# Four graph layers on one core: the first layer's scatter and norm ahead of the node MLP, six edge chunks fetched ahead

### What is the reference?

```python
h = relu(layernorm(x));  x = x + L0(h, edge_index, edge_attr_2, ...)   # 100000 nodes x 16, 50000 edges
h = relu(layernorm(x));  x = x + L1(h, edge_index, ...)                # the change is between L0 and L1
h = relu(layernorm(x));  x = x + L2(h, edge_index, edge_type_8, ...)
h = relu(layernorm(x));  x = x + L3(h, edge_weight, src, dst)          # four propagation steps

def L0(x, (row, col), ...):
    msg = sum over 16 basis terms of t_k * (x[col] @ w_k)
    return segment_sum(msg, row)

def L1(x, (src, dst), ...):                    # hidden width 256
    h = relu(x @ pre_w1 + pre_b1) @ pre_w2 + pre_b2
    msg = relu(h[src] @ conv_w + conv_b)
    agg = segment_sum(msg, dst)
    return tanh(relu(concat(h, agg) @ post_w1 + post_b1) @ post_w2 + post_b2)
```

### What was edited?

The node MLP reads `h1` in place of `h0`. All seven turns of the scatter and the mend are issued in the first layer's phase; a norm phase of its own (the function that the second norm uses, 8 pieces) then makes `h1`; then the node MLP runs, without the norm's steps. Beside it GpSimd gathers `LEAD` = 6 edge chunks, from the start of the phase.

```diff
-AHEAD, LEAD, HELD = 6, 3, 1
+AHEAD, LEAD = 6, 6
...
-def node_mlp_phase(nc, s, w, first_table, add_table, table, out, tiles, edge_rows, beside):
+def node_mlp_phase(nc, s, w, table, out, tiles, edge_rows):
...
-        norm = NormSteps(ph, nc, s, PIECE, add_table, table)
...
-        src, dst = node_rows(first_table), node_rows(out)
-        beside(ph, block)
+        src, dst = node_rows(table), node_rows(out)
...
-                if 0 <= piece < PIECES and step < 2:
-                    norm.act(act, piece)[step]()
...
-                    for n, step in enumerate(norm.dve(dve, piece)):
-                        if at[n] == (u - WHEN) % PACE:
-                            step()
...
-            pool.sem_inc(mended, 1)
-            pool.wait_ge(norm.stored, 32 * PIECES)
             pool.sem_inc(tick, 1)
             for c in range(LEAD):
...
-                scatter_part(st, block, nc, s, "write0", by_src, [scans], msgs, tables["agg0"], 0, HELD)
+                scatter_part(st, block, nc, s, "write0", by_src, [scans], msgs, tables["agg0"])
+                mend_part(st, block, nc, s, "mend0", [(made, 1), (carry_set, 1)], by_src["end_key"], carry[:], tables["agg0"], NODES - 1)
             half.close()
-
-            def write_rest(ph, block):
-                scatter_part(ph, block, nc, s, "write0_rest", by_src, [], msgs, tables["agg0"], HELD, TURNS)
-                mend_part(ph, block, nc, s, "mend0", [], by_src["end_key"], carry[:], tables["agg0"], NODES - 1)
-
-            node_mlp_phase(nc, s, w, tables["h0"], tables["agg0"], tables["h1"], tables["mlp"], tiles, edge_rows, write_rest)
+            norm_phase(nc, s, "norm1", tables["agg0"], tables["h1"], s["place"])
+            node_mlp_phase(nc, s, w, tables["h1"], tables["mlp"], tiles, edge_rows)
```

More of the change, by code:

```diff
@@ L1638, in node_mlp_phase @@
     UNITS = CHUNKS * NS
-    PIECE, PACE, WHEN = 50, 3, 92
-    PIECES = NODE_COLS // PIECE
     with Phase(nc, "nmlp") as ph:
-        norm = NormSteps(ph, nc, s, PIECE, add_table, table)
         rows = ph.sb("rows", [N, 2, W])
@@ L1656, in node_mlp_phase @@
         landed, put = ([ph.sem(f"{n}{b}") for b in range(2)] for n in ("landed", "put"))
-        mended = ph.sem("mended")
         ring = s["ring"]
         block = ph.block()
-        src, dst = node_rows(first_table), node_rows(out)
-        beside(ph, block)
+        src, dst = node_rows(table), node_rows(out)
         @block.sync
@@ L1681, in _ @@
                     store(c - 1)
[L1682 to L1689, removed]
             store(CHUNKS - 1)
@@ L1692, in _ @@
                 sp.wait_ge(put[b], 32 * ((CHUNKS + 1 - b) // 2))
-            sp.wait_ge(norm.stored, 32 * PIECES)
         @block.tensor
@@ L1792, in _ @@
                     tanh(u // NS - 1)
-                piece, step = (u - WHEN) // PACE, (u - WHEN) % PACE
-                if 0 <= piece < PIECES and step < 2:
-                    norm.act(act, piece)[step]()
             tanh(CHUNKS - 1)
@@ L1817, in _ @@
             dve.wait_ge(cleared, 1)
-            at = (0, 0, 0, 0, 1, 1, 2, 2, 2, 2, 2)
             for u in range(UNITS):
@@ L1827, in _ @@
                                             ALU.add, ALU.max).then_inc(mid_ok, 1)
-                piece = (u - WHEN) // PACE
-                if 0 <= piece < PIECES:
-                    for n, step in enumerate(norm.dve(dve, piece)):
-                        if at[n] == (u - WHEN) % PACE:
-                            step()
                 if c + 1 < CHUNKS and q < 5:
```

### What does the profiler show before the change?

One profiled execution on the slowest core, in us unless ns is written; L12 is line 12 of the kernel. 1 busy time (PEld: TensorE's weight loads), 2 busy tenths in 40 slices (PEclk: granted clock), 3 DMA queues, 4 the chain that ended last, 5 costly groups with the idle time before them and its releaser, 6 DMA issues. The chain is left out here.

```text
span 8518.3 us, 52066 instructions
## 1 busy us (share of the span) xinstructions
PE 3689.3 (43%) x13686; PEld 1889.4 (22%) x13749; DVE 3352.1 (39%) x7275; ACT 1615.4 (19%) x3038; POOL 5805.2 (68%) x5956
## 2 busy tenths in 40 slices
PE   4645416659899999788256454006000000000000
PEld 1101104424444444334144454004000000000000
DVE  8957638744564555334567533005000000000000
ACT  5856510023443323222100000003000000000000
POOL 3777767777325777777277677772777777777775
PEclk9755559779999999899677655558555555555555
DMA  6000010001111010000211221005111111111002
GB/s 199 5 11 15 15 40 7 7 16 22 44 50 22 16 20 16 16 16 15 67 12 20 23 14 15 20 20 155 12 14 13 13 15 11 13 11 7 7 7 65
DMA packets 292982, 229.96 MB, mean 27 GB/s; under 512 B 175525, under 2 KB 260937, under 8 KB 288297
## 3 DMA queue, kind: packets, MB, share of 16 engines
q0 software_dynamic: 189360, 55.86, 8.6%
q1 hardware_dynamic: 101776, 163.30, 6.6%
q10 hardware_dynamic: 1548, 7.40, 0.3%
HBM read 112.75 MB, written 113.33 MB: 27 GB/s over the span
## 5 line engine op out<-in xcount | busy, mean ns | idle before, releaser
L2567 POOL DMA_INDIRECT prop_rows<-step,places x1176 | 1111.7, 945 | 365.1 <-issue 360.3
L1216 PE MATMUL steps_bank<-ident,msgs 128*16 128x128 f32 x4 | 1.5, 381 | 2005.8 <-DVE msgs L927 2005.8
L1722 PE MATMUL nmlp_mid_ps<-nmlp_hid,w_self 128*128 128x500 f32 x1600 | 712.3, 588 | 1.1 <-DVE nmlp_mid L1826 1.1
L1622 POOL DMA_INDIRECT msgs<-t_h,tile_src x392 | 396.3, 1011 | 437.5 <-DMA t_h<-nmlp_norm_h 263.1
L2588 DVE TENSOR_TENSOR msgs<-prop_rows,weight 128x128 f32<-128x128 f32 x196 | 57.7, 295 | 1373.1 <-DMA prop_rows<-step,places 1373.1
L1004 POOL DMA_INDIRECT layer_rows<-t_h,b_gather x392 | 376.1, 959 | 255.2 <-POOLq L86 136.0
L758 POOL DMA_INDIRECT sorted_once<-low_a_data,low_a_place x392 | 392.6, 1002 | 228.3 <-issue 118.9
L1976 POOL DMA_INDIRECT t_mlp<-msgs,tile_write x392 | 397.4, 1014 | 155.9 <-issue 120.8
L1280 POOL DMA_INDIRECT t_agg<-msgs,a_write_i x392 | 404.0, 1031 | 128.8 <-issue 118.9
L758 POOL DMA_INDIRECT sorted_src<-high_a_data,high_a_place x392 | 395.0, 1008 | 141.3 <-issue 118.6
L1004 POOL DMA_INDIRECT msg_rows<-t_h,a_gather x392 | 380.6, 971 | 136.2 <-issue 117.9
(11 more groups left out here) (409 smaller groups left out, 9206.2 us busy)
## 6 DMA issues: line engine op xcount, KB each, us to landing
prop_rows<-step,places POOLq DMA_INDIRECT x1176
t_agg<-zero SPq DMA_DIRECT2D x12, 1400.0 KB
nrel_sums<-t_agg SPq DMA_DIRECT2D x25, 672.0 KB
emlp_same<-same_flat SPq DMA_DIRECT2D x14, 896.0 KB
step<-msgs SPq DMA_DIRECT2D x18, 448.0 KB, 2.7
sorted_once<-low_a_data,low_a_place POOLq DMA_INDIRECT x392
sorted_src<-high_a_data,high_a_place POOLq DMA_INDIRECT x392
msg_rows<-t_h,a_gather POOLq DMA_INDIRECT x392
```

The lines of the kernel that those rows point to most:

```text
L1622: pool.indirect_dma_start(out=rows[:, b, e, k * F:(k + 1) * F], out_offset=None, in_=table, in_offset=bass.IndirectOffsetOnAxis(ap=numbers ...
L1722: last = nc.tensor.matmul(mid_ps[:, h, 0:M], w["self"][:, j, h * P:(h + 1) * P], hid[:, u % 2, j, :], start=(j == 0), stop=(j == 1))
L2567: pool.indirect_dma_start(out=rows[:, g, k * width:(k + 1) * width], out_offset=None, in_=table, in_offset=bass.IndirectOffsetOnAxis(ap=ga ...
```

### What were the times without the change?

| | us |
|---|---|
| median of 3 runs | 8535.58 |
| lowest, highest | 8516.84, 8542.51 |
| span of the profiled execution | 8518.3 |
| busy TensorE / VectorE / ScalarE / GpSimd in it | 3689.3 / 3352.1 / 1615.4 / 5805.2 |
| first load of the node MLP's rows | 1789.2 |
| last matmul of the node MLP starts | 2760.8 |
| last matmul of the edge MLP starts | 4098.7 |

### Did it help?

Run time went up by 5.0%.

The changed kernel takes 8957.19 us (median; 8949.86 to 8960.42) against 8535.83 us of the kernel before, run beside it: 421 us more, ratio 1.0497, 95% interval [1.0482, 1.0512].

The account below looks back on a forecast made before the run. The prediction took the stretch to be a chain of phases, each bound by another engine. Its terms, 540 - 40 - 60 = +440 us, gave 8970 us, range 8925 to 9000 us, with chance 0.98 of slower.

Parts of the forecast that it names:

- The start of the node MLP: Ahead of the node MLP: 427 us of writes, some 8 us landing and mending, 113 us of norm; plus 540 us.
- a scatter that hides behind the message stage: First layer: scatter hidden after all, leaving 113 us of norm less 100 us, about 8549 us; held very unlikely.
- The node MLP: Node MLP without the norm's steps, beside which TensorE was busy only 144.5 of 160 us: 40 us given back.
- The edge MLP: Edge MLP, where TensorE idles 107 of 560 us: three more chunks fetched early give back 60 us.
- half of the idle time: Edge MLP: fetches end three chunks sooner but the lag grows as before, so about half credited: 60 us.
- the place of each store behind a fetch: Edge MLP: each result store sits behind a fetch, and the two result buffers hold VectorE up; no separate size.
- The sum, 440 us: Whole stretch the change acts on: 540 - 40 - 60 = +440 us, for 8970 us.

### Why was the prediction right, and which term was off?

The main cause of the outcome is that the first layer's scatter now stands in front of the node MLP. Of its 392 indirect writes 336 used to be issued by GpSimd beside TensorE's work; with the new order TensorE can't start until the last has landed. Moving the scatter alone into the first layer's phase, with everything else as before, cost 417.4 us, where the whole change cost 421.4 us, each against the kernel before run beside it; in the spans of the profiled executions it is 418.3 of 437.6 us. The other two parts nearly cancel: a norm of its own ahead of the node MLP costs 68.7 us, and six chunks fetched ahead in place of three make the edge MLP 58 us shorter by the trace (1333.4 to 1275.2 us).

- The start of the node MLP. The prediction took 336 writes x 1.27 us, a mend and 113 us of norm with its phase boundaries, 540 us in all. The trace has 543.3 us: the node MLP's first load moved from 1789.2 to 2332.5 us. Of that the norm, from its first load at 2225.3 us, takes 107.2 us. This step held: in a stretch of 435 us GpSimd issued 339 transfers, 1.28 us each, while every other engine stood still and the DMA engines were 5% busy. The pace was taken from a write at the hand-over, where the first layer's other work was done; the turn of 56 writes ahead of it, beside that work, took 86.5 us, 1.54 us each, and would have given 519 us for the 336 writes. The outcome that could have undone the step, a scatter that hides behind the message stage, did not come about: the last gather is issued just ahead of the first write, at 1694 us.
- The node MLP. The prediction gave back 40 us, TensorE's idle time beside the norm's steps; it was 51.7 us. This is the term that was mis-sized, and part of it was put down to the wrong cause. Before, SyncE's queue waited 43.5 us for the mend before it loaded for the norm. VectorE stood 12.1 us on that load, with the cast of the node MLP's next rows behind it in its queue, and TensorE stood 11.1 us on the cast; with some smaller waits it idled 13 us of the 60 us around it, and ran at a granted clock of 0.58 from 2239 to 2248 us, just behind the wait. That was the late scatter's doing: with the scatter alone ahead, and the norm still beside the node MLP, the node MLP was already 16.8 us shorter (975.8 to 959.0 us). Moving the norm out gave the other 34.9 us, of which 27.5 us were TensorE's idle time in the stretch of the norm's steps, nearly all of it waits for ScalarE; the cause of the last few us stays open.
- The edge MLP. The prediction gave back 60 us and the trace has 58.8 us. The mechanism was the predicted one: two result buffers, and a GpSimd that needs longer for a chunk of 84 transfers than TensorE does. The prediction put this at 107 against 86 us; where VectorE waits, chunks come about 109 to 110 us apart, and 86 us apart where nothing waits. VectorE's waits for a buffer fell from 106.2 to 49.8 us, and came back to 103.7 us when the changed kernel fetched three chunks ahead. That half of the idle time would come back was a guess of the prediction, and that it came out so closely is in part luck. One point of it is not borne out: the prediction blamed the place of each store behind a fetch, and with the stores issued first the waits fell only to 41.2 us. As GpSimd also lost 44 us at its first store in that run, what the order alone is worth is not shown.
- The sum, 440 us, stands against 432.8 us in the two traces up to the end of the edge MLP, and 421 us in the medians. Added to 8535.58 us it gives 8976 us, which the prediction put at 8970 us; the measured 8957 us lies within the range of 8925 to 9000 us.

Issuing the 336 writes beside TensorE had thus been worth nearly their whole length. The long idle time cost nothing further through TensorE's clock: the granted clock was 0.50 from 2339 to 2345 us and 1.00 from 2350 us on, and the kernel before started its node MLP in the same way, at 0.50 from 1796 to 1806 us.

The Trainium skill, "Perfetto Trace Analysis", section "DMA Instruction — SWDGE (GPSIMD)", says that the window the profiler shows for such a transfer ends when its descriptors are written, not when the data have moved. The trace agrees: a scatter's write shows 0.97 us on GpSimd, and lands 2.1 us after its issue by the median. The length of the scatter is therefore read from the spacing of the writes, 1.27 us, and the landing of the last one is added to it.

### What carries over to other kernels?

Indirect transfers that run beside another engine's work cost nothing only as long as nobody needs their result; when an order is made stricter, price each such queue as count times issue pace, with the pace read where the engines beside it do what they will do then, and add it in full. A queue that gets shorter gives back only the rounds in which it was the slower one: count the rounds that wait before and after, here five and three (one of these a short one), at 21 us for a full wait. And when an engine idles during some work, follow the wait back through each queue to what started it (here from TensorE over VectorE and SyncE to GpSimd's mend) before putting the idle time down to that work.

### What did the runs show of the hardware?

- Beside the node MLP the indirect writes came nearly as fast as alone: the last 336 writes took 435 us in the kernel before (1789.97 to 2225.02 us, 1.30 us each), and alone they come 1.27 us apart. Beside the end of the first layer they did not: in the changed kernel, from 1715 to 1760 us, VectorE was busy 42.73 of 45 us and GpSimd issued 24 writes, 1.9 us each, single ones showing up to 5.34 us. No run separates which of VectorE's operations slow them.
- After TensorE had idled for 596 us at a granted clock of 0.50, the clock was 0.50 from 2339 to 2345 us, and 1.00 from 2350 us on; after 55 us of idle time, in the kernel before, it was 0.50 from 1796 to 1806 us and 0.99 from 1806 to 1812 us.
- A wait of TensorE costs a little more than its length: in the kernel before, after a wait of 21.18 us, the eight matmuls right behind it took 6.20 us, at a granted clock of 0.50 from 3506 to 3512 us, and the next eight of the same line 3.60 us, at 1.00 from 3514 to 3518 us.
